# Normalisation of 25 tiles in five groups, with squares and their row sums on ScalarE

**Trace summary.** How to read it: one execution, slowest core, us unless ns; L and a number is a source line. 1 busy time by engine, 2 the same in 40 slices (tenths; PEclk the granted TensorE clock), 3 DMA queues, 4 the chain that set the end, 5 groups by cost and what they waited for, 6 DMA issues and landing times. The chain is left out here.

```text
span 4783.7 us, 86591 instructions
## 1 busy us (share of the span) xinstructions
PE 3182.4 (67%) x23551; PEld 1892.3 (40%) x23551; DVE 2949.8 (62%) x8769; ACT 1877.2 (39%) x6577; POOL 2498.3 (52%) x2504
## 2 busy tenths in 40 slices
PE   3677887788847554899566666566665576664293
PEld 2313211333314333677344444344443344443172
DVE  6897898655563565222466666466666376667525
ACT  0000000000004776211177776277776287776210
POOL 4777700677733776000077776177775277774100
PEclk8797899555555555999755555655555655555597
DMA  2000001333321000000244444344443433442000
GB/s 91 18 2 6 2 1 43 95 105 105 106 48 12 9 9 8 25 16 0 55 122 105 105 105 87 81 110 106 105 105 75 101 105 104 104 104 63 20 1 29
DMA packets 201216, 297.98 MB, mean 62 GB/s; under 512 B 110660, under 2 KB 140319, under 8 KB 201023
## 3 DMA queue, kind: packets, MB, share of 16 engines
q0 software_dynamic: 108656, 245.98, 20.9%
q1 hardware_dynamic: 92398, 50.07, 4.2%
HBM read 272.84 MB, written 23.05 MB: 62 GB/s over the span
## 5 line engine op out<-in xcount | busy, mean ns | idle before, releaser
L719 POOL DMA_INDIRECT work<-table_att,work x1368 | 1353.8, 990 | 1130.3 <-ACT work L817 714.5
L888 PE MATMUL psum<-ident,work 128*128 128x128 f32 x1656 | 559.0, 475 | 444.0 <-ACT work L841 442.6
L738 DVE TENSOR_TENSOR work<-work 128x512 f32<-128x512 f32 x414 | 288.0, 696 | 611.9 <-issue 284.6
L896 PE MATMUL psum<-work 128*32 128x65 f32 (+1 forms) x13248 | 417.8, 294 | 313.7 <-ACT work L848 280.2
L888 PEld LDWEIGHTS psum<-ident,work 128*128 128x128 f32 x1656 | 301.6, 182 | 744.4 <-ACT work L841 578.5
L661 POOL DMA_INDIRECT work<-table_sum,index x415 | 392.8, 947 | 365.1 <-SPq L1508 239.0
L841 ACT ACTIVATE work<-work 128x128 f32<-128x128 f32 x1656 | 529.4, 391 | 133.5 <-DVE work L758 132.5
L831 ACT ACTIVATE work<-psum,work 128x128 f32<-128x128 f32 x1656 | 472.4, 369 | 236.3 <-DVE work L767 230.4
L503 ACT ACTIVATE stats<-stats 128x25 f32<-128x25 f32 x5 | 1.1, 223 | 1395.2 <-DVE stats L493 1395.2
L436 POOL DMA_INDIRECT sorted<-xt x400 | 423.1, 1058 | 183.1 <-issue 121.7
L672 PE MATMUL psum<-work 128*128 128x256 f32 x830 | 433.8, 637 | 123.5 <-DVE work L635 46.2
(11 more groups left out here) (292 smaller groups left out, 4362.7 us busy)
## 6 DMA issues: line engine op xcount, KB each, us to landing
work<-table_att,work POOLq DMA_INDIRECT x1368
table_att<-acc SPq DMA_DIRECT2D x75, 132.0 KB
acc<-table_att SPq DMA_DIRECT2D x12, 812.5 KB, 17.6
work<-table_sum,index POOLq DMA_INDIRECT x415, 2.7
sorted<-xt POOLq DMA_INDIRECT x400, 2.2
sorted<-work SPq DMA_DIRECT2D x8, 622.5 KB, 8.2
work<-sorted SPq DMA_DIRECT2D x8, 622.5 KB, 8.0
work<-table_gate,work POOLq DMA_INDIRECT x288
```

The lines of the kernel that those rows point to most:

```text
L719: nc.gpsimd.indirect_dma_start(out=rows[s][:, t, :], out_offset=None, in_=table[:, 0:rw], in_offset=bass.IndirectOffsetOnAxis(ap=f.index[s ...
L888: nc.tensor.transpose(ps_p[s % 2][:, t * P:(t + 1) * P], f.pt[s % 2][:, t, :], m.ident[:, :]).then_inc(turned2, 1)
L896: ins = nc.tensor.matmul(ps_s[s % 2][DB * h:DB * (h + 1), t, :], f.p[s % 2][:, t, DB * h:DB * (h + 1)], rows[s][:, t, h * w1:(h + 1) * w1] ...
```

**Starting point.**

| what | value |
|---|---|
| three runs, us | 4791.31, 4795.85, 4803.54 |
| median, us | 4795.85 |
| the profiled execution's own time, us | 4785.39 |
| its span, first to last instruction, us | 4783.7 |
| PE busy (share of the span) | 3182.4 us (67%) |
| DVE | 2949.8 us (62%) |
| ACT | 1877.2 us (39%) |
| POOL | 2498.3 us (52%) |

**Task.**

```python
def _layernorm(x, axis=-1, eps=1e-05):
    m = jnp.mean(x, axis=axis, keepdims=True)
    v = jnp.var(x, axis=axis, keepdims=True)
    return (x - m) / jnp.sqrt(v + eps)
...
    x = x + _L0_gnn_ref(_layernorm(x, axis=-1), L0_gnn_weight, L0_gnn_bias, edge_weight, src, dst)
    x = x + _L0_ffn_ref(_layernorm(x, axis=-1)[None], ...)[0]
    x = x + _L1_gnn_ref(_layernorm(x, axis=-1), edge_index, ...)
    x = x + _L1_ffn_ref(_layernorm(x, axis=-1)[None], ...)[0]
    return x
```

**Patch.**

`norm_rows` now goes by five groups of five tiles (GN = 5). DVE sums a group's rows and makes the negative mean; ACT takes for each tile the squares of x minus the mean, with their row sum as a second output, and for each group the square root with the division by 256 and epsilon in it; DVE takes a group's reciprocal and scales each tile in one operation straight from x (add the negative mean, multiply by the reciprocal). The scratch of the squares is five tiles of the work space. `done` counts groups.

`project` no longer holds SP's weight loads behind `after`; TensorE waits for the tile's group ahead of each turn. norm1 and norm2 share a stage with the projection behind them, norm4 with `finish`, whose multiplication, addition and store go group by group.

```diff
+        nc.vector.memset(m.eps[:, :], LN_EPS)
...
-def norm_rows(nc, block, m, name, src, dst, square=None, done=None):
...
+def norm_rows(nc, block, m, name, src, dst, done=None):
+    summed, squared, steps = (m.sem(f"{name}_{s}") for s in ("summed", "squared", "steps"))
+    mean, var, std = (m.stats[:, k, 0:NT] for k in range(3))
+    groups = NT // GN
     @block.vector
     def _(dve):
         chain = Chain(dve, steps)
-        chain.next(nc.vector.tensor_reduce(mean, src, AX.X, ALU.add))
-        chain.next(nc.vector.tensor_scalar(mean, mean, 1.0 / D, None, ALU.mult))
-        chain.next(nc.vector.tensor_tensor(dst, src, wide(mean), ALU.subtract))
-        chain.next(nc.vector.tensor_tensor(square, dst, dst, ALU.mult))
-        chain.next(nc.vector.tensor_reduce(var, square, AX.X, ALU.add))
-        nc.vector.tensor_scalar(var, var, 1.0 / D, LN_EPS, ALU.mult, ALU.add).then_inc(var_ready, 1)
-        dve.wait_ge(std_ready, 1)
-        chain.next(nc.vector.reciprocal(std, std))
-        chain.next(nc.vector.tensor_tensor(dst, dst, wide(std), ALU.mult))
-        if done is not None:
-            dve.sem_inc(done, 1)
+        for g in range(groups):
+            at = slice(g * GN, (g + 1) * GN)
+            chain.next(nc.vector.tensor_reduce(mean[:, at], src[:, at, :], AX.X, ALU.add))
+            nc.vector.tensor_scalar(mean[:, at], mean[:, at], -1.0 / D, None, ALU.mult).then_inc(summed, 1)
+        dve.wait_ge(summed, groups)
+        for g in range(groups):
+            at = slice(g * GN, (g + 1) * GN)
+            dve.wait_ge(squared, g + 1)
+            chain.next(nc.vector.reciprocal(std[:, at], std[:, at]))
+            for t in range(g * GN, (g + 1) * GN):
+                ins = nc.vector.tensor_scalar(dst[:, t, :], src[:, t, :], mean[:, t:t + 1], std[:, t:t + 1], ALU.add, ALU.mult)
+            if done is not None:
+                ins.then_inc(done, 1)
+            else:
+                chain.next(ins)
     @block.scalar
     def _(act):
-        act.wait_ge(var_ready, 1)
-        nc.scalar.activation(std, var, ACT.Sqrt).then_inc(std_ready, 1)
+        filled = m.sem(f"{name}_filled")
+        for g in range(groups):
+            at = slice(g * GN, (g + 1) * GN)
+            act.wait_ge(summed, g + 1)
+            for t in range(g * GN, (g + 1) * GN):
+                ins = nc.scalar.activation(m.squares[:, t % GN, :], src[:, t, :], ACT.Square, bias=mean[:, t:t + 1], accum_out=var[:, t:t + 1])
+            ins.then_inc(filled, 1)
+            act.wait_ge(filled, g + 1)
+            nc.scalar.activation(std[:, at], var[:, at], ACT.Sqrt, scale=1.0 / D, bias=m.eps[:, 0:1]).then_inc(squared, 1)
...
     def _(sp):
-        if after is not None:
-            sp.wait_ge(after, 1)
         sp.dma_start(wt[:, :, 0:width], w_in.rearrange("(k p) n -> p k n", p=P)).then_inc(loaded, 16)
...
         def turn(t):
             if t >= TB:
                 pe.wait_ge(copied, t - TB + 1)
+            if after is not None:
+                pe.wait_ge(after, t // GN + 1)
...
-        if after is not None:
-            pe.wait_ge(after, 1)
         turn(0)
...
-def finish(nc, block, m, gamma_in, beta_in, y_out):
+def finish(nc, block, m, gamma_in, beta_in, y_out, normed):
...
-        sp.wait_ge(made, 1)
-        sp.dma_start(y_out[0:(NT - 1) * P, :].rearrange("(t p) d -> p t d", p=P), m.xn[:, 0:NT - 1, :]).then_inc(stored, 16)
+        for g in range(groups):
+            sp.wait_ge(made, g + 1)
+            first, last = g * GN, min((g + 1) * GN, NT - 1)
+            sp.dma_start(y_out[first * P:last * P, :].rearrange("(t p) d -> p t d", p=P), m.xn[:, first:last, :]).then_inc(stored, 16)
...
+        dve.wait_ge(normed, groups)
         dve.wait_ge(loaded, 32)
         chain.next(nc.vector.tensor_tensor(m.x[:, :, :], m.x[:, :, :], m.prod[:, 0, :].unsqueeze(1).to_broadcast([P, NT, D]), ALU.add))
-        chain.next(nc.vector.tensor_tensor(m.xn[:, :, :], m.xn[:, :, :], m.bias[:, :].unsqueeze(1).to_broadcast([P, NT, D]), ALU.mult))
-        nc.vector.tensor_tensor(m.xn[:, :, :], m.xn[:, :, :], m.x[:, :, :], ALU.add).then_inc(made, 1)
+        for g in range(groups):
+            at = slice(g * GN, (g + 1) * GN)
+            nc.vector.tensor_tensor(m.xn[:, at, :], m.xn[:, at, :], m.bias[:, :].unsqueeze(1).to_broadcast([P, GN, D]), ALU.mult).then_inc(scaled, 1)
+            dve.wait_ge(scaled, g + 1)
+            nc.vector.tensor_tensor(m.xn[:, at, :], m.xn[:, at, :], m.x[:, at, :], ALU.add).then_inc(made, 1)
```

In the program, the second and the third of these stages are now one (norm2 stands in the same way with `l0p`, norm4 with `finish`; norm3 keeps a stage of its own):

```diff
         with Stage(nc, m) as block:
             add_sums(nc, block, m, "addsum", a["L0_gnn_bias"])
-            norm_rows(nc, block, m, "norm1", m.x[:, :, :], xn, square=hidden)
-
-        with Stage(nc, m) as block:
-            project(nc, block, m, "gate", a["L0_ffn_W_gat"], 16, m.xn, table_gate, a["L0_ffn_att_src"], a["L0_ffn_att_dst"], ends_gate, keep_t=m.xt)
+            normed = m.sem("norm1_done")
+            norm_rows(nc, block, m, "norm1", m.x[:, :, :], xn, done=normed)
+            project(nc, block, m, "gate", a["L0_ffn_W_gat"], 16, m.xn, table_gate, a["L0_ffn_att_src"], a["L0_ffn_att_dst"], ends_gate, keep_t=m.xt,
+                    after=normed)
```

More of the change, by code:

```diff
@@ L1327, in _ @@
                     nc.vector.scalar_tensor_tensor(out[:, t, :], ps_y[j], gate, out[:, t, :], ALU.mult, ALU.add).then_inc(added, 1)
-def finish(nc, block, m, gamma_in, beta_in, y_out):
-    loaded, steps, made, stored = m.sem("fin_loaded"), m.sem("fin_steps"), m.sem("fin_made"), m.sem("fin_stored")
+def finish(nc, block, m, gamma_in, beta_in, y_out, normed):
+    loaded, steps, scaled, made, stored = m.sem("fin_loaded"), m.sem("fin_steps"), m.sem("fin_scaled"), m.sem("fin_made"), m.sem("fin_stored")
+    groups = NT // GN
     @block.sync
@@ L1411, in memory @@
     m.rank_keys = m.work[:, 12800:13056].bitcast(BF16)
+    m.squares = m.work[:, 5400:5400 + GN * D].rearrange("p (k d) -> p k d", k=GN)
     m.empty = m.work[:, 13200:13200 + 3 * NCS]
@@ L1423, in memory @@
     m.stats = sb("stats", [P, 3, NT])
+    m.eps = sb("eps", [P, 1])
     m.bias, m.prod, m.att = sb("bias", [P, D]), sb("prod", [P, 2, D]), sb("att", [P, 2, D])
@@ L1558, in program @@
             experts(nc, block, m, "ffn0", 4, m.x, (a["L0_ffn_W1"], a["L0_ffn_b1"], a["L0_ffn_W2"], a["L0_ffn_b2"]))
-        with Stage(nc, m) as block:
-            norm_rows(nc, block, m, "norm2", m.x[:, :, :], xn, square=hidden)
         layers = (("W1", "as1", "ad1", "b1"), ("W2", "as2", "ad2", "b2"), ("WN", "asN", "adN", "bN"))
@@ L1564, in program @@
             with Stage(nc, m) as block:
+                normed = None
+                if k == 0:
+                    normed = m.sem("norm2_done")
+                    norm_rows(nc, block, m, "norm2", m.x[:, :, :], xn, done=normed)
                 project(nc, block, m, f"l{k}p", a["L1_gnn_" + w], D, m.xn if k == 0 else hidden, table_att,
-                        a["L1_gnn_" + att_src], a["L1_gnn_" + att_dst], ends_att)
+                        a["L1_gnn_" + att_src], a["L1_gnn_" + att_dst], ends_att, after=normed)
             with Stage(nc, m) as block:
@@ L1580, in program @@
         with Stage(nc, m) as block:
-            norm_rows(nc, block, m, "norm4", xn, xn)
-        with Stage(nc, m) as block:
-            finish(nc, block, m, a["L1_ffn_gamma"], a["L1_ffn_beta"], y_out)
+            normed = m.sem("norm4_done")
+            norm_rows(nc, block, m, "norm4", xn, xn, done=normed)
+            finish(nc, block, m, a["L1_ffn_gamma"], a["L1_ffn_beta"], y_out, normed)
 _INS = ["x", "src", "dst", "edge_weight", "L0_gnn_weight", "L0_gnn_bias", "L0_ffn_W_gat", "L0_ffn_att_src", "L0_ffn_att_dst",
```

4 lines of the change are left out of this document (3 added, 1 removed).

**Forecast.** No engine bounds it throughout; around five normalisations VectorE's wide passes alone are the path. Gains 22.1 + 20.9 + 21.1 + 15.9 + 25.0 = 105 us, so 4795.85 - 105 = 4691 us, range 4674 to 4718.

**After the run.** New time over old: 0.9776, so faster.

The changed kernel takes 4690.49 us (median of four runs, 4683.90 to 4694.15), the kernel before, run again beside it, 4798.34: a ratio of 0.9776, with a 95% interval of 0.9763 to 0.9788, or 108 us less. The forecast was 4691 us, 105 less. In a second session of five runs the ratio was 0.9795 (0.9783 to 0.9808), about 98 us less (96 at the medians). The profiled execution after took 4693.02 us, its span 4691.3.

What follows compares the result with a forecast made beforehand.

Steps and rivals of the forecast that it cites:

- The square with its row sum, 0.50: ScalarE in each normalisation: one 128x256 square with row sum each 0.50 us, between floor 0.41 and ceiling 0.71.
- squares that do not overlap: Rival: ScalarE's squares take 0.71 us a tile, gain falls to 79, time 4717; chance 0.12.
- the dear square: Rival: square with its sum far dearer, 12.5 us per 0.1 us a tile, at 1.55 4822; chance 0.03.
- The load, 1.30 on the path in four of five calls: ScalarE's table load stands behind the first five squares, 1.30 us; none ahead of the gate projection.
- the rival of twice the price: Load costs another 1.30 four times, ScalarE waiting for its own results: 4696; within the forecast's 0.70.
- Scaling, 0.33: VectorE scales each 128x256 tile in one operation, 0.26 to 0.36 us, 0.33 taken.
- The slow rate: Rival: VectorE's scaling at the wide two-operand pass's rate, 0.49 us a tile, time 4707; chance 0.07.
- T, 19.4 and 18.5: One normalisation, first row sum to last scaled tile: 19.4 us in four calls, 18.5 ahead of gate projection; was 35.3.
- The places: Gains: first projection 22.1, gate projection 20.9, first attention layer 21.1, norm ahead of routing 15.9, end 25.0 us.
- the weights' wait: Variant: the wait for projection weights comes back, some 4 us in each of two places: 4699; within the forecast's 0.70.
- The first stage giving nothing back: Rival: sorting behind the first projection runs slower beside GpSimd's scatter, losing its 22.1 us: 4713; chance 0.05.
- the prediction's own sign that a later stage gives back what the norms gain: One of three listed signs that would show the prediction wrong; no size given.

Runs made afterwards that it cites:

- second profile: The changed kernel run once more without an edit, for another profile: 4692.61 us, ratio 0.9795 to the kernel before.

**Why the prediction was right.**

*The square with its row sum, 0.50.* Measured 0.49. Both of its parts came: 0.40 from a square to its read-out, where 0.41 was worked out (the 0.22 for 32 columns in that working is 0.21 by its rows, which leaves the 0.41), and 0.09 from that to the next square. The reasoning from a small copy in a row (the next activation starts 0.09 after it) carried over to the read-out, a form that the trace of before did not hold. The rivals of squares that do not overlap and of the dear square are out; doubling the squares confirmed the slope.

*The load, 1.30 on the path in four of five calls.* Measured 1.29 from the load's start to the root's (2242.38 to 2243.67). Taking it off the path gave 1.3 back. Nothing stood behind it, so the rival of twice the price is out, and with it, for a load in this place, the drain of which the Trainium skill speaks ("ScalarE: Activation LUTs", What ACT_TABLE_LOAD costs): here the load starts 0.02 behind the last read-out's end (2242.36) and the root 0.01 behind the load's.

*Scaling, 0.33.* Five in 1.70, a pitch of 0.32; beside the scatter of the first stage 1.75 to 1.88. The slow rate is out.

*T, 19.4 and 18.5.* Measured 19.4 in the first stage, 19.0 to 19.1 in three, 17.7 ahead of the gate projection. The term furthest off is VectorE's row sum of a group: 1.74 was taken, 1.60 came (2238.07 to 2239.67), since the next sum starts while the small multiplication still runs. A reciprocal with five scalings came at 1.84 instead of 1.94 (1383.83 to 1385.67 in the gate projection's call), so VectorE's own path, estimated from these rows, is some 17.4 instead of 18.5. ScalarE's groups came at 2.79 instead of 2.85, and its path without the load at 17.7 instead of 18.1. So one step was wrong: ahead of the gate projection VectorE was to end last, and ScalarE did, as the last reciprocal's wait of 0.26 for the root shows; the paths lie so close that the time hardly tells.

*The places.* All five within 2 us, the largest miss, 1.8, at the end: the tail was 6.4 where 7.6 was taken, and T 0.4 shorter. The prediction's sentence that the projections with attention vectors do not go group by group was right, and moving the fold shows its price: 3.4 us, and 4.4 without the load's 1.3. A small step was wrong though harmless: had the weights' wait come back, it would have cost 13 us in three places, not 4 in each of two.

*The first stage giving nothing back.* As the rival put it, it is out: the key transfer came 22 us earlier, and the first list took 255.8 in the second profile. The reason given against it was weak, though: in the profile of before GpSimd worked on the scatter until 608.7 us (239 before 847.64), and the first list was sorted beside it, from 133.5 to 391.3. And the rival's concern, with the prediction's own sign that a later stage gives back what the norms gain, came in part: making the first normalisation wide again cost 4 to 8 us and not 18. The untouched stages took 3675.1, 3669.9, 3675.7 and 3681.9 us in the four programs whose first normalisation is wide, and 3684.2 to 3710.8 in the ten profiles with a grouped one, none of which lies as low as any of the four, the nearest by 2.3 only, one execution each. The difference is spread over gate attention, the second list and the attention layers, all stages in which GpSimd gathers or scatters rows. In an attention layer it goes with the length of GpSimd's gathers (the changed kernel once more, then the one with a wide first normalisation, groups of GpSimd in that layer):

```profile
L720 POOL DMA_INDIRECT work<-table_att,work x456 | 458.1, 1005 | 606.5 <-ACT work L818 467.8 <-issue 132.9 <-PE psum L897 5.8
```

```profile
L758 POOL DMA_INDIRECT work<-table_att,work x456 | 450.0, 987 | 607.0 <-ACT work L856 468.4 <-issue 135.5 <-PE psum L935 3.0
```

Most of the idle time shown (467.8 and 468.4) stands ahead of the layer; in it GpSimd goes from gather to gather and waits 5.8 and 3.0 us for others, so its gathers set the layer's length: 8.1 us more in the gathers, 7.7 more in the layer (621.0 and 613.3). The same holds in all 14 profiles: the first layer less its gathers is 162.2 to 163.7 us, with gathers of 450.0 to 459.2, and the other two layers are alike. Of the gathers from 30 us behind its start on, 60 of 437 took over 1.15 us in the first and 37 of 436 in the second, and the long ones lay beside VectorE's passes of 512 columns for 55 to 57% of their time, the short ones for 36 to 37%. That the phase between the two loops is what differs was only argued; what makes the gathers longer, and why the first normalisation's form should matter to them, stays open. By the timed runs the loss is smaller than by the profiles: the gain was 108 us in one session and 98 in the other, where the places give 108.6. So it was partly luck that the forecast met the time of the first session this closely: its own sum was 3.6 short in the places, and up to ten were lost elsewhere.

**What to carry to other kernels.**

Where one engine makes wide passes alone, work by groups of tiles can turn the sum of the passes into the longer of two engines' paths, as it did here, and the new operation's price was well met by the pitch, not the duration, of its nearest neighbours. Look then at what lies on the new path by position alone: a table load that an idle engine can take at the stage's start, a fold that is queued behind the last group, an addition whose operands have long been there. And read a gain by its places as well as by the whole: stages that nothing touched differed by more than several of the gains.

**What the runs showed of the hardware.**

- An activation with a row sum was two instructions here; the second took 186 ns, but added 0.09 us to the pitch.
- Beside GpSimd's additions of 128x1280 (five in 14.3 us) VectorE's TENSOR_SCALAR operations were held up, from 0.17 us to 1.42 and from 1.71 to 6.56 for five, while a row sum of the same tile kept its 1.47.
- The square needed no load of its own behind the square root: with 125 squares and 25 roots in turn there were five loads, one at the first square of the program and one at the first root of four of the five calls.
- GpSimd's gathers of one kind lasted 987 to 1007 ns in the mean in the first attention layer of the 14 profiles, 450.0 to 459.2 us for 456 of them, and the layer's length moved with them.
